# Opening ordered by the first batch's features, and an earlier entry chain for the last dense pass

### Which function is being tuned?

```python
# layer 0, gated linear attention (16 heads of 8)
q, k, v = heads(x @ Wq.T), heads(x @ Wk.T), heads(x @ Wv.T)
g = heads(sigmoid(x @ Wg.T + bg))
qf, kf = softplus(q) * (g + 1e-06), softplus(k)
kv_cum, z_cum = cumsum(kf[..., :, None] * v[..., None, :], axis=2), cumsum(kf, axis=2)
out = einsum('bhtd,bhtde->bhte', qf, kv_cum) / (einsum('bhtd,bhtd->bht', qf, z_cum) + 1e-06)
...
# layer 0, experts, twice: z is what the first loop left
for _ in range(2):
    z_norm = rmsnorm(z, norm_w)
    scores = softmax(z_norm @ router_w)
    cw = top-2 of scores, normalised
    z = sum over e of cw[..., e] * ((silu(z_norm @ w1[e]) * (z_norm @ w3[e])) @ w2[e])
```

### What was edited?

It has two parts. In the opening, TensorE projects the second batch before it turns the second half; ScalarE reads the first batch's features before it takes the second half, and clears the key bands and pads the query weights after the second batch's; the gate's bias product uses all 128 rows, with a bias tile that is zero but for its first row. In the experts, the gathered answers are mixed in at sorted tiles 22 and 23, the last dense pass's statistics stand at tile 24, its norm at 26 and its transposes and take at 28; its first unit is issued before the last two tiles' transposes, and its logits before the last tile's down product.

```diff
--- before.py
+++ after.py
@@ -62,8 +62,8 @@
             return ctx.enter_context(nc.sbuf_tensor(name, shape, dt))
 
         signals = {}
-        READY = {"ident": 1, "vx_const": 3, "zeros": 4, "const": 5, "bqk_zero": 6, "wp_zero": 7,
-                 "const_late": 8, "const_route": 10}
+        READY = {"ident": 1, "gate_rows": 2, "vx_const": 4, "zeros": 5, "const": 6, "bqk_zero": 7, "wp_zero": 8,
+                 "const_late": 9, "const_route": 11}
         ROUTED = {("logits", 0): 1, ("logits", 1): 2, ("chosen", 0): 3, ("counts", 0): 4, ("slots", 0): 5,
                   ("experts", 0): 6, ("logits", 2): 7, ("chosen", 1): 8, ("counts", 1): 9, ("slots", 1): 10,
                   ("experts", 1): 11, ("logits", 3): 12}
@@ -100,7 +100,7 @@
         masks = sb("masks", [P, 3, P])
         onesf = masks[:, 1, :]
         bgrow = sb("bgrow", [1, D])
-        bghead = sb("bghead", [1, D])
+        bghead = sb("bghead", [P, D])
         woc = sb("woc", [P, 3, D])
         sums = sb("sums", [P, 2, QT, DH + 1, H])
         inverse_den = sb("inverse_den", [P, 2, QT, H])
@@ -408,6 +408,7 @@
 
             act.wait_ge(sig("wself_in"), 16)
             act.wait_ge(sig("bg_in"), 16)
+            act.wait_ge(sig("constants"), READY["gate_rows"])
             for w in range(3):
                 act.activation(wfeat[:, w, :].rearrange("p (h d) -> p h d", d=DH),
                                wself[:, w, :].rearrange("p (d h) -> p h d", d=DH), ACT.Copy)
@@ -445,6 +446,7 @@
 
         def pad_weights(act, L):
 
+            act.wait_ge(sig("wx_in"), 16)
             src = wx[:, L, 0, :].rearrange("p (d g i) -> p g i d", d=DH, g=NG)
             dst = WP[:, L, :, :].rearrange("p g (i r) -> p g i r", r=32)[:, :, :, 0:DH]
             act.activation(dst, src, ACT.Copy).then_inc(sig("wp"), 1)
@@ -497,7 +499,7 @@
                     t = slice(j * P, (j + 1) * P)
                     pe.matmul(projected(j), XNT[:, t], wfeat[:, :, :].rearrange("p w d -> p (w d)"),
                               start=True, stop=False, skip_group_check=True)
-                    ins = pe.matmul(projected(j)[:, 2 * D:3 * D], onesf[0:1, :], bghead[0:1, :],
+                    ins = pe.matmul(projected(j)[:, 2 * D:3 * D], onesf, bghead[:, :],
                                     start=False, stop=True, skip_group_check=True)
                 ins.then_inc(sig("self_proj"), 1)
 
@@ -525,8 +527,8 @@
                 ins.then_inc(sig("outer_sum"), 1)
 
             features(0)
+            features(1)
             entry_turn(pe, 0, 1)
-            features(1)
             context_keys(pe)
             for j in range(NT):
                 cumulate_outer(j)
@@ -584,8 +586,13 @@
             for b in range(B):
                 pair(b)
                 if b == 0:
-                    keys_clear(act, (3,))
+                    entry_take(act, 0, 1)
                     keys_take(act, 0)
+                if b == 1:
+                    keys_clear(act, range(NG))
+                    act.wait_ge(sig("constants"), READY["wp_zero"])
+                    for L in range(2):
+                        pad_weights(act, L)
             take_mixed(act, 0)
             entry_root(act, ch, 1, 0)
 
@@ -1302,7 +1309,8 @@
         def tile_down_step(i):
             return NE + i + 1
 
-        SORTED_MIX_AT = 27
+        SORTED_MIX_AT = 23
+        LAST_STATS_AT, LAST_NORM_AT, LAST_TURN_AT = 24, 26, 28
 
         def mix_step(m):
             return m + 1 + (2 * PAIRS + 1 if m >= NE else 0)
@@ -1325,6 +1333,7 @@
                 pe.wait_ge(sig("gated"), unit_step(g - 3))
             if g == UPS:
                 pe.wait_ge(sig("gated"), tile_step(TILES - 3))
+                pe.wait_ge(sig("sorted_taken"), 8)
             if g == UPS + 1:
                 pe.wait_ge(sig("gated"), tile_step(TILES - 1))
             if g == UPS + 2:
@@ -1497,18 +1506,19 @@
                     keys_half_tensor(pe, 1)
                     starts = expert_starts(1)
                     turn_sorted(4)
+                if i == LAST_TURN_AT:
+                    pass_turn(pe, 3)
                 if i == SLOT_TILES + 1:
                     pe.wait_ge(sig("keys"), 2)
                     pe.wait_ge(sig("w_sums"), 1)
                     pe.matmul(bank(7)[:, 0:2], onesf, wscale[:, :], start=True, stop=True).then_inc(sig("w_total"), 1)
+            unit_up(pe, UPS)
             turn_tile(TILES - 2)
             tile_down(TILES - 3, starts[SLOT_TILES - 3])
             turn_tile(TILES - 1)
             tile_down(TILES - 2, starts[SLOT_TILES - 2])
+            pass_logits(pe, 3)
             tile_down(TILES - 1, starts[SLOT_TILES - 1])
-            pass_turn(pe, 3)
-            unit_up(pe, UPS)
-            pass_logits(pe, 3)
             unit_up(pe, UPS + 1)
             unit_up(pe, UPS + 2)
 
@@ -1594,9 +1604,10 @@
                     keys_half_scalar(act, 0)
                     keys_half_scalar(act, 1)
                     take_sorted(4)
+                if i == LAST_TURN_AT:
+                    pass_scalar(act, 3)
             take_hidden(TILES - 2)
             take_hidden(TILES - 1)
-            pass_scalar(act, 3)
 
         def moe_variance(dve, ch, half):
 
@@ -1875,9 +1886,10 @@
                     mix_choice(dve, ch, 0, 0)
                 if i == SORTED_MIX_AT:
                     mix_choice(dve, ch, 0, 1)
-                if i == 28:
+                if i == LAST_STATS_AT:
                     pass_stats(dve, ch, 3)
-            pass_norm(dve, ch, 3)
+                if i == LAST_NORM_AT:
+                    pass_norm(dve, ch, 3)
             take_answers(2 * PAIRS - 2)
             take_answers(2 * PAIRS - 1)
             for g in range(UPS, UNITS_MOE):
@@ -2705,6 +2717,7 @@
             ch.link(pool.memset(ident[:, :], 0.0))
             pool.affine_select(out=ident[:, :], in_=ident[:, :], compare_op=ALU.not_equal, fill=1.0,
                                base=0, pattern=[[-1, P]], channel_multiplier=1).then_inc(sig("constants"), 1)
+            pool.memset(bghead[:, :], 0.0).then_inc(sig("constants"), 1)
             pool.memset(VX[:, :, :, DH + 1:32], 0.0).then_inc(sig("constants"), 1)
             pool.memset(VX[:, :, :, DH:DH + 1], 1.0).then_inc(sig("constants"), 1)
             ch.link(pool.memset(masks[:, :, :], 1.0))
@@ -2776,13 +2789,6 @@
             by_head(act)
             entry_root(act, ch, 0, 1)
             entry_take(act, 0, 0)
-            keys_clear(act, (0, 1))
-            entry_take(act, 0, 1)
-            keys_clear(act, (2,))
-            act.wait_ge(sig("constants"), READY["wp_zero"])
-            act.wait_ge(sig("wx_in"), 16)
-            for L in range(2):
-                pad_weights(act, L)
             self_scalar(act, ch)
             cross_scalar(act, ch, 0)
             experts_scalar(act, ch)
```

### Where does the old version spend its time?

How to read it: one execution, slowest core, us unless ns; L and a number is a source line. 1 busy time by engine, 2 the same in 40 slices (tenths; PEclk the granted TensorE clock), 3 DMA queues, 4 the chain that set the end, 5 groups by cost and what they waited for, 6 DMA issues and landing times.

```text
span 571.4 us, 9255 instructions
## 1 busy us (share of the span) xinstructions
PE 489.3 (86%) x3121; PEld 282.1 (49%) x3121; DVE 444.9 (78%) x1174; ACT 278.5 (49%) x519; POOL 202.6 (35%) x169
## 2 busy tenths in 40 slices
PE   7799899999998999898999726656678999999866
PEld 5344666666555666565555301221224656666423
DVE  7589866776587566265875889999997789998996
ACT  4632356555544244442443246556531477776555
POOL 8624000000002305313400038999991255543130
PEclk9899899999999999998999955887889999998989
DMA  5500170000010302312100000000001000000001
GB/s 140 161 21 1 28 231 2 1 2 2 1 48 11 94 11 83 108 51 67 46 1 1 2 0 0 0 0 1 1 0 46 2 2 2 2 2 2 1 1 38
DMA packets 25250, 17.28 MB, mean 30 GB/s; under 512 B 2962, under 2 KB 24020, under 8 KB 25204
## 3 DMA queue, kind: packets, MB, share of 16 engines
q1 hardware_dynamic: 24180, 14.59, 9.0%
q0 software_dynamic: 1024, 2.10, 1.2%
HBM read 10.00 MB, written 5.51 MB: 27 GB/s over the span
## 4 chain that ended last, share of the span: by engine, by line
PE 30%; DVE 28%; issue 6%; ACT 4%; POOL 2%; DMA 1%; DVEq 0%; SPq 0%; ACTq 0%; POOLq 0%
DVE PS L2189 6%; PE PS L1334 6%; DVE VA L2202 6%; PE PS L807 5%; DVE PS L2195 3%; PE PS L852 3%; PE PS L1376 3%; PE PS L869 3%; PE PS L1443 2%; POOL OT L2605 1%; PE PS L1465 1%; PE PS L827 1%; DVE XN L1794 1%; DMA answers<-OT 1%; PE PS L879 1%
## 5 line engine op out<-in xcount | busy, mean ns | idle before, releaser
L852 PE MATMUL PS<-QM,KP 32*128 32x256 f32 x512 | 92.1, 400 | 1.2 <-ACT E L1040 0.8
L807 PE MATMUL PS<-KP,QP 32*128 32x256 f32 x512 | 78.0, 400 | 0.2 <-ACT QP L1018 0.2
L1040 ACT ACTIVATE E<-PS 128x512 f32<-128x512 f32 x100 | 56.1, 595 | 36.4 <-PE PS L852 23.3
L2595 POOL DMA_INDIRECT sorted<-VA,slot_of x16 | 15.7, 980 | 145.1 <-DVE expert_at L1728 128.1
L852 PEld LDWEIGHTS PS<-QM,KP 32*128 32x128 f32 x512 | 60.8, 186 | 6.4 <-issue 4.9
L356 PE MATMUL PS<-KSA,select 128*128 128x512 bf16 x64 | 26.1, 500 | 41.3 <-ACT KSA L2086 29.5
L1334 PE MATMUL PS<-XNT,KSA 128*128 128x512 f32 x128 | 60.5, 612 | 0.8 <-ACT XNT L1517 0.8
L807 PEld LDWEIGHTS PS<-KP,QP 32*128 32x128 f32 x512 | 51.5, 184 | 14.3 <-issue 9.9
L1115 DVE CUSTOM_DVE_ANT_0 SCR<-PS,KSA 128x256 f32<-128x256 f32 x128 | 47.5, 420 | 9.1 <-PE PS L807 8.3
L1110 DVE TENSOR_REDUCE MXT<-PS 128x2 f32<-128x512 f32 x64 | 41.1, 686 | 15.5 <-PE PS L807 15.4
L2570 POOL TENSOR_TENSOR VA<-VA,KSA 128x512 f32<-128x512 f32 x28 | 35.2, 1275 | 37.7 <-ACT VA L1045 37.7
(11 more groups left out here) (335 smaller groups left out, 1059.7 us busy)
## 6 DMA issues: line engine op xcount, KB each, us to landing
KSA<-in_w SPq DMA_DIRECT2D x2, 1024.0 KB, 6.8
sorted<-zeros SPq DMA_DIRECT2D x2, 960.0 KB, 6.4
answers<-OT SPq DMA_DIRECT2D x14, 128.0 KB, 1.9
KSA<-in_w SPq DMA_DIRECT2D x2, 512.0 KB, 9.2
QP<-sorted SPq DMA_DIRECT2D x4, 256.0 KB, 3.1
QP<-sorted SPq DMA_DIRECT2D x2, 448.0 KB, 4.8
X<-in_x SPq DMA_DIRECT2D x2, 256.0 KB, 3.4
SCR<-in_ctxT SPq DMA_DIRECT2D x1, 512.0 KB, 6.1
```

The costliest lines, as they stand in the source:

```text
L807: ins = pe.matmul(score_bank(n, i)[:, q * S:(q + 1) * S], QP[rows(i), g, t:t + P], KP[rows(i), g, b * S:(b + 1) * S], start=True, stop=Tru ...
L852: ins = pe.matmul(o[:, kt * S:(kt + 1) * S], KP[rows(i), g, t:t + P], QM[rows(i), g, b * S:(b + 1) * S], start=True, stop=True, skip_group ...
L1040: act.activation(slot(m, j), drain_bank(L, m, j), ACT.Exp).then_inc(sig("exps"), 1)
```

### What were the times without the change?

| what | value |
|---|---|
| time, median of 3 runs | 574.53 us |
| profiled execution, its own time | 573.09 us |
| profiled execution, its span | 571.4 us |
| mean granted TensorE clock | 0.943 |
| TensorE busy | 489.3 us (86%) |
| VectorE busy | 444.9 us (78%) |
| ScalarE busy | 278.5 us (49%) |
| GpSimd busy | 202.6 us (35%) |
| issue, share of the chain of waits | 6% |

### What was predicted before the run?

In the opening and before the last dense pass, TensorE was taken to wait for chains of short steps. 574.5 - 3.5 - 3.0 = 568.0, with a little lost downstream 568.5 us; range 565.5 to 572.0.

### What happened to the run time?

New time over old: 0.9843, so faster.

The kernel after takes 564.95 us (median; 564.07 to 565.89), the kernel before in the same comparison 574.19 us. The ratio is 0.9843 with a 95% interval of 0.9808 to 0.9878, so 9.0 us are gained, 7.0 to 11.0 us by the interval. Forecast were 568.5 us and a range from 565.5 us: the direction was right and the gain was larger than the range allows.

What follows compares the result with a forecast made beforehand.

Steps and rivals of the forecast that it cites:

- the last dense pass, forecast at 3 us: Way into the last dense pass: gain 3.9 us, less about 1 us for held-up tiles, so 3 us.
- The opening, forecast at 3.5 us: Opening: earlier batch read counted at 2.5 us plus full-height bias product at 1 us, together 3.5 us.
- The new order: Opening: reading the first batch first moves ScalarE's chain up about 3 us, of which 2.5 us were counted.
- The full-height bias product: Opening: removes most of 0.76 us idle before its weight load, six times on TensorE's path: 1 us.
- The deferred key clears and weight pads: Opening: about 4 us of clears behind batch 1's takes, expected hidden where ScalarE waits for TensorE's sums.
- VectorE's inserted blocks hold up tiles: Last sorted tiles: VectorE's inserted blocks delay tiles, costing about 1 us of the 3.9 us gain.
- The clock: Last dense pass, first unit: four products take 3.68 us, 0.92 each against 0.45; lowered clock costs 1.9 us.
- TensorE's waiting for statistics, norm and take: Before the last dense pass's first unit: about 2.0 us of TensorE idle beside 0.66 us of transposes.
- With a little lost downstream: After both stretches: most of the gain should arrive; a little lost moves 568.0 to 568.5 us.

### Why was the prediction wrong?

The main cause of the measured 9.0 us (7.0 to 11.0) is the last dense pass, forecast at 3 us and worth 5.6 us: from the last sorted load's transposes to the pass's third down product the trace shortened from 34.49 to 28.86 us, and with this part of the change alone to 28.85 us. In times, with the new opening in place in both, this part made the kernel 4.8 to 5.8 us faster (570.25 us without it; 565.43 us with it but for the early first unit, 564.49 us with it but for the full-height bias product). By the traces the opening gave 2.9 us, and 0.45 us arose where nothing was changed.

**The opening, forecast at 3.5 us: near, but not by its two terms.** From the first feature product to the first transposes of the self-attention output the trace took 34.42 us before and 31.43 us after, 3.0 us less; with the opening part alone it took 30.49 us, 3.9 us less. By times, the opening part alone gave 1.7 us (0.2 to 3.1); its profiled execution lost 1.6 us to a clock fall at 140 to 146 us that the other traces do not have.

The new order was put at 2.5 us. With the order alone changed, and the bias product left at one row, the same length took 31.67 us, 2.75 us less than before. Some 0.5 us of it is a term that the forecast put at nothing: the wait of 3.40 us before the first outer-product sums cost clock too. In all four traces with the old order TensorE idled 3.40 to 3.42 us there, between 22 and 24 us 0.50 to 0.77 of the clock was granted, and the first two tiles' sums took 5.66 to 6.73 us. In all four with the new order it idled 1.16 to 1.40 us, the clock stayed full, and they took 4.93 to 5.24 us, with a second wait of 0.71 to 1.02 us in them. The loss is passed on: where they took 6.73 us, the whole length was 1.07 us longer, 35.49 us.

The full-height bias product was put at 1 us. With one row the weight load before each bias product waits 0.76 us, with full height 0.24 us. On the opening's length this was worth 1.18 us between two traces that both kept full clock there (31.67 and 30.49 us), and 0.24 us in the kernel after, where GpSimd's part of the context's keys came late. Even that was lost behind it: put back to one row, the kernel took 564.49 us against 564.95 us, though in separate comparisons. Full height makes TensorE wait 2.75 us for VectorE in place of 1.39 us, and in two of three traces its clock fell behind that wait, by which the way from that wait to the second output transposes took 20.68 and 20.87 us, against 19.40 us in the third. The forecast did not ask what TensorE does with time it gains ahead of another engine.

**The deferred key clears and weight pads were to be hidden: right.** They took 4.6 us of ScalarE from 22.5 us on, and ScalarE was free again 2.0 us before it could read the third batch.

**The step that failed: the last pass at 3.9 us for idle time and clock, "less about 1 us that VectorE's inserted blocks hold up tiles: 3 us".** The blocks held up nothing: the tiles' up products kept starting every 1.52 or 1.53 us, as before the change. VectorE had stood idle for 0.77 to 1.43 us at a time between the steps of these tiles, and the blocks took that time. Single steps came later (one began 2.38 us behind the one before it), but TensorE did not wait for them. Two more terms had no price in the forecast, the early first unit and a collision. The runs size the terms of what the pass gave:

- The clock: 1.7 us, forecast 1.9 us. Eight unused products between the last tile and the first unit, with nothing else changed, brought 3.51 us from the unit's start to the logits' start down to 1.82 us. The Trainium skill, "TensorE: Matmul & The Clock Gate", Part 1, says that the array's clock is halved when the engine has been idle. The trace agrees on the level: over the unit 0.61 was granted, behind a stretch in which TensorE was busy for 2.08 of 4.17 us, and 1.00 once that was filled. Two waits of 1.23 and 0.78 us with 0.66 us of transposes between them were enough here.
- The first unit ahead of the last two tiles' transposes: 0.66 us. With the unit and the logits put back behind the tiles the pass took 29.52 us in place of 28.86 us.
- A collision that moved to where it costs nothing: 0.7 us. In the kernel before, a gate step of VectorE on the way to the pass's first mix took 0.87 us in place of 0.19 us, since GpSimd's padding step had started 0.22 us earlier. Moving only the padding step shortened the pass by 0.68 us. The change moved VectorE's chain ahead of it by luck: the padding step then stretched a later step of VectorE to 1.01 us, for which nothing waited. The Trainium skill, "GPSIMD Engine Reference", section Specifications, says that GpSimd shares its SBUF interfaces with VectorE and contends with instructions with two SBUF inputs; the stretched step is one, though others like it ran beside the padding step in 0.19 us.
- TensorE's waiting for statistics, norm and take, net of what was inserted among the tiles: 2.6 us, forecast 2.0 us, or 1.0 us net. With VectorE's chain in its old place, the clock kept full by the unused products and the gate step not stretched, the pass took 32.11 us; with the chain moved and the first unit still behind the tiles it took 29.52 us.

**"With a little lost downstream": wrong.** From the pass's third down product to the end the distance of the two profiles stays at 9.0 us. But 0.45 us of that distance arose between the two sorted passes, where nothing was changed: TensorE waited 0.31 us before a sorted load's transposes in this one trace, and 0.66 to 0.94 us in the seven others. Why is open.

How much of the 9.0 us is the change's and how much the executions'? In a later comparison, the whole change but for the bias product's height gave 7.4 us (564.49 against 571.93), and but for the early first unit 6.5 us (565.43), nearer the forecast's 6. The kernel before itself ran from 570.02 to 577.64 us there. The last pass's length hardly drifts (28.85 and 28.86 us in three traces with this part whole); the opening's does, by 0.9 us between two traces of the same opening at full clock. That the time fell outside the range is best put down to the undersized last pass and such drift together; how they share the excess over the range is not shown.

### What carries over to other kernels?

When a chain of short steps on one engine keeps another waiting, look for idle time of the first engine some tiles earlier and put the chain there; charge it only where a block is longer than the idle time of the pipeline stages that it can be spread over. Count the waiting of TensorE at its length plus what its clock loses in the products behind it, read from the same products elsewhere in the trace. And time given back to an engine ahead of a wait for another is not a gain: it can lower the clock and cost more than it saved.

### What did the runs show of the hardware?

- A weight load of one row behind full-height products waited 0.76 us, one of full height 0.24 us.
- When a GpSimd operation of 2.79 us started, in five of eight traces one VectorE instruction with two SBUF inputs took 0.87 to 1.01 us in place of 0.19 to 0.22 us, and where another of the same kind followed during the GpSimd operation it took 0.19 us again. In a sixth, where such an instruction began 0.75 us into the operation, it took 0.34 us. In all six it ended 1.08 to 1.13 us behind the operation's start, so what held these instructions ended about 1.1 us into it, and not with it. In the seventh, the kernel after with its first unit behind the tiles, another instruction was stretched, with one input, late in the operation; it ended when the operation did:

```profile
274.63 0.19 DVE L1707 TENSOR_REDUCE tok<-gates 128x4 f32<-128x32 f32 x1
274.86 0.82 DVE L1708 TENSOR_SCALAR tok<-tok 128x4 f32<-128x4 f32 x1
...
272.85 2.79 POOL L2763 TENSOR_SCALAR OT<-SCR 128x1024 f32<-128x1024 uint8 x1
```

  In the eighth none was. What decides it is open. In the kernel with the opening part alone the gate step that began 0.13 us ahead of the GpSimd operation was not stretched, and the following one was:

```profile
273.11 0.19 DVE L1701 TENSOR_TENSOR gates<-gates,chosen 128x32 f32<-128x32 f32 x1
273.34 0.98 DVE L1702 TENSOR_TENSOR gates<-gates,tok 128x32 f32<-128x32 f32 x1
...
273.24 2.79 POOL L2758 TENSOR_SCALAR OT<-SCR 128x1024 f32<-128x1024 uint8 x1
```

- The clock does not fall at the same places in each execution: in three of four traces with the old opening it fell near 60 us, behind an idle time of about 2.1 us; in the fourth, with the same instructions, it did not, nor in the four with the new opening, behind 1.9 to 2.1 us. That moves the second output transposes by about 1 us, as much as one term of this forecast. Behind the longer wait of 3.40 us near 22 us it fell in all four.
